# Half-array scores and a stream-transposed maximum in a decoder layer

### What does this kernel compute?

```python
qn = _layernorm(q, qln_g, qln_b)
q_ = qn @ Wq.T
kk = _layernorm(k, kvln_g, kvln_b) @ Wk.T
vv = _layernorm(v, kvln_g, kvln_b) @ Wv.T
...
scores = jnp.einsum('bqhd,bkhd->bhqk', qh, kh) / np.sqrt(DHEAD)
attn = jax.nn.softmax(scores, axis=-1)
y = jnp.einsum('bhqk,bkhd->bqhd', attn, vh).reshape(b, lq, d)
g = jax.nn.sigmoid(qn @ Wg.T + bg)
return y * g @ Wo.T
```

### What does the change do?

- Scores: the contraction of a group of four heads stood on 109 rows (96 of stacked parts, 13 of maxima), with 4 x 100 queries masked per head. Now each head of a group has 25 rows of its own at partitions 0, 32, 64 or 96 (one for minus the maximum, 8 for each of three parts), and the two heads of a half (rows 0 to 56, or 64 to 120) share one matmul of 57 rows, their 2 x 100 queries placed block-diagonally. A score step is four matmuls of 200 columns, in alternate halves of the array's rows, where it was two of 400.
- Maxima: query-head pairs are regrouped in 12 tiles of 32 queries by 4 heads and one rest tile. VectorE transposes the maxima in 32 by 32 blocks, GpSimd subtracts them from the queries' rows and multiplies by a mask; TensorE's transpose (fill "M0") and the 13 rows of maxima are gone.
- Values: the eight value matmuls of a key tile are issued together, every second step; there are four buffers of exponentials. The first maximum unit of a step is issued right behind the score matmuls.
- Loads: keys and queries reach their row places through DRAM. The context of a batch is loaded at step 8 of the period before the one that loaded it until now. The unrolled end of the pipeline has six periods, where it had four.

```diff
+CONTEXT_AT = 8
...
-    RT = -(-QW // P)
-    LASTR = QW - (RT - 1) * P
+    QT32 = N // 32
+    REST = N - 32 * QT32
+    RT = HG * QT32 + 1
     CH = 3
     CHW = [S // CH + (1 if c < S % CH else 0) for c in range(CH)]
     CHO = [sum(CHW[:c]) for c in range(CH)]
     UNITS = RT * CH
-    MROW = 96
-    DEPTH = MROW + RT
+    PARTS = 1 + 3 * DH
+    UNIT = [(tile, c) for cc in range(QT32) for c in range(CH) for tile in (QT32 * r + cc for r in (2, 0, 3, 1))]
+    UNIT += [(RT - 1, c) for c in range(CH)]
...
+    q_dram = nc.dram_tensor("q_dram", (2, P, TOK), F16, kind="Internal").ap()
+    k_dram = nc.dram_tensor("k_dram", (2, 2, P, S), F16, kind="Internal").ap()
+    def heads(part, j):
+        return part.rearrange("(r j d) s -> j d r s", r=HG, d=DH)[j]
+    def sheets(planes, k, j):
+        return planes[32 * j + 1 + DH * k:32 * j + 1 + DH * k + DH, :, :]
...
-                if isinstance(n, int) and n < 4:
-                    wait_past(sp, ctx_normed, n - 1)
-                else:
-                    sp.wait_ge(scored, STEPS * (n - 3))
+                if not isinstance(n, int) or n > 1:
+                    sp.wait_ge(ctx_normed, n - 1)
+                    wait_past(sp, scored, STEPS * (n - 4) + CONTEXT_AT)
...
-            for k, part in enumerate((qhi, qlo, qhi)):
-                for g in range(GR):
-                    sp.dma_start(qrows[32 * k:32 * k + 32, g, :], part[32 * g:32 * g + 32, :]).then_inc(qrows_in, 16)
+            for i, part in enumerate((qhi[:, :], qlo[:, 0:TOK])):
+                sp.dma_start(q_dram[i], part).then_inc(q_stored, 16)
+            sp.wait_ge(planes_set, 1)
+            sp.wait_ge(q_stored, 32)
+            for k, i in enumerate((0, 1, 0)):
+                for j in range(GR):
+                    sp.dma_start(sheets(qrows, k, j), heads(q_dram[i], j)).then_inc(qrows_in, 16)
...
-                ahead = later(batch, 3)
+                if "B" in has:
+                    n, s = num(later(batch, 1)), later(batch, 1)[1]
+                    wait_past(sp, scored, STEPS * (n - 1))
+                    sp.wait_ge(klo_done, KC * (n + 1))
+                    for i, part in enumerate((khi[s], klo[s])):
+                        sp.dma_start(k_dram[s, i], part[:, :]).then_inc(k_stored, 16)
+                    sp.wait_ge(k_stored, 32 * (n + 1))
+                    for k, i in enumerate((0, 0, 1)):
+                        for j in range(GR):
+                            sp.dma_start(sheets(ks[s], k, j)[:, :, 0:S], heads(k_dram[s, i], j)).then_inc(ks_in[s], 16)
+                ahead = later(batch, 4)
                 if not isinstance(batch[0], int) or 2 <= num(ahead) < B:
                     load_context(ahead)
-                if "B" in has:
-                    n, s = num(later(batch, 1)), later(batch, 1)[1]
-                    if isinstance(n, int):
-                        wait_past(sp, scored, STEPS * (n - 1))
-                    sp.wait_ge(klo_done, KC * (n + 1))
-                    for k, part in enumerate((khi, khi, klo)):
-                        for g in range(GR):
-                            sp.dma_start(ks[s][32 * k:32 * k + 32, g, :], part[s][32 * g:32 * g + 32, :])\
-                              .then_inc(ks_in[s], 16)
...
+            def place_max(batch):
+                n, s = num(batch), batch[1]
+                if isinstance(n, int) and n == 0:
+                    pool.wait_ge(qrows_in, 16 * 3 * GR)
+                wait_past(pool, scored, STEPS * (n - 1))
+                pool.wait_ge(max_done, n + 1)
+                full = QT32 * 32
+                src = qrows[:, :, n * N:n * N + N] if isinstance(n, int) else qrows[:, :, bass.ds(n * N, N)]
+                rows = mrow[:, :, :].rearrange("p t i -> p (t i)")
+                nc.gpsimd.tensor_tensor(qless[:, :, full:N], src[:, :, full:N],
+                                        rows[:, HG * full:HG * full + HG * REST].rearrange("p (g i) -> p g i", g=HG),
+                                        ALU.subtract)
+                nc.gpsimd.tensor_tensor(qless[:, :, 0:full], src[:, :, 0:full],
+                                        rows[:, 0:HG * full].rearrange("p (g i) -> p g i", g=HG),
+                                        ALU.subtract).then_inc(max_taken, 1)
+                pool.drain()
+                shape = [P, HG, 2, N]
+                nc.gpsimd.tensor_tensor(qs[s][:, :, :, :], qless[:, :, :].unsqueeze(2).to_broadcast(shape),
+                                        pairmask[:, :].unsqueeze(1).unsqueeze(3).to_broadcast(shape),
+                                        ALU.mult).then_inc(qs_done, 1)
...
-                    for g in range(GR):
-                        src = qrows[:, g, n * N:n * N + N] if isinstance(n, int) else qrows[:, g, bass.ds(n * N, N)]
-                        last = nc.gpsimd.tensor_tensor(
-                            qs[s][0:96, g * GW:g * GW + GW].rearrange("p (h q) -> p h q", h=HG),
-                            repeat(src, 96, HG), widen(stackmask[:, :], 96, N), ALU.mult)
-                    last.then_inc(qs_done, 1)
...
-                    pool.wait_ge(w_read, w_at("M0", n) + 1)
-                    nc.gpsimd.tensor_tensor(qs[s][MROW:DEPTH, :].rearrange("p (c q) -> p c q", q=P),
-                                            repeat(mrow[MROW:DEPTH, :], RT, RT), widen(rowmask[MROW:DEPTH, :], RT, P),
-                                            ALU.mult).then_inc(max_stacked, 1)
-                    pool.drain()
+                    place_max(later(batch, 1))
...
-                        wait_past(act, pv_done, STEPS * n + u - 1)
-                        nc.scalar.activation(pr[h][0:w, :, :, :].rearrange("p g h q -> p g (h q)"), score[h][0:w],
+                        wait_past(act, pv_done, KT * n + u // 2 - 1)
+                        nc.scalar.activation(pr[u % 4][0:w, :, :, :].rearrange("p g h q -> p g (h q)"), score[h][0:w],
                                              ACT.Exp, scale=SCALE).then_inc(exp_done, 1)
...
+            nc.vector.memset(qrows[:, :, :], 0.0)
+            nc.vector.memset(qrest[:, :, :, :], 0.0)
+            nc.vector.memset(mx[:, :, :], 0.0)
+            for s in range(2):
+                last = nc.vector.memset(ks[s][:, :, :], 1.0)
+            last.then_inc(planes_set, 1)
...
+            rest = qhi[:, :].rearrange("p (b q) -> p b q", b=B)[:, :, QT32 * 32:N]
+            for j in range(HG):
+                for g in range(HG):
+                    last = nc.vector.tensor_tensor(qrest[:, :, j, REST * g:REST * g + REST], rest,
+                                                   headmask[:, HG * g + j:HG * g + j + 1].unsqueeze(2).to_broadcast([P, B, REST]),
+                                                   ALU.mult)
+            last.then_inc(qrest_done, 1)
...
-                        rt, c = unit // CH, unit % CH
-                        w = P if rt < RT - 1 else LASTR
+                        tile, c = UNIT[unit]
                         dve.wait_ge(mx_filled, UNITS * n + unit + 1)
-                        nc.vector.reduce_max(mxs[s][0:w, rt, c:c + 1], mxp[unit_slot(s, unit)][0:w, 0:CHW[c]], AXL.X)\
+                        nc.vector.reduce_max(mxs[s][:, tile, c:c + 1], mxp[unit_slot(s, unit)][:, 0:CHW[c]], AXL.X)\
                           .then_inc(mx_reduced, 1)
                         if unit == UNITS - 1:
                             dve.drain()
-                            nc.vector.reduce_max(mx[:, :], mxs[s][:, :, :], AXL.X).then_inc(max_done, 1)
+                            nc.vector.reduce_max(mx[:, :, 0], mxs[s][:, :, :], AXL.X)
+                            dve.drain()
+                            wait_past(dve, max_taken, n)
+                            nc.vector.transpose(mrow[:, :, :].rearrange("p t i -> p (t i)"),
+                                                mx[:, :, :].rearrange("p t i -> p (t i)")).then_inc(max_done, 1)
...
-                if kind == "M":
-                    pe.wait_ge(max_done, n + 1)
-                    last = nc.tensor.matmul(wk[MROW:DEPTH, 0:P], mx[:, :], ident[:, :], start=True, stop=True)
...
-                rt, c = unit // CH, unit % CH
-                w = P if rt < RT - 1 else LASTR
+                tile, c = UNIT[unit]
                 if unit == 0:
+                    if isinstance(n, int) and n == 0:
+                        pe.wait_ge(qrest_done, 1)
                     pe.wait_ge(qbd_done, n + 1)
                     pe.wait_ge(khi_done, KC * (n + 1))
                 wait_past(pe, mx_reduced, UNITS * n + unit - 1)
-                rows = qbd[s][:, :, :].rearrange("p h q -> p (h q)")[:, P * rt:P * rt + w]
-                nc.tensor.matmul(mxp[unit_slot(s, unit)][0:w, 0:CHW[c]], rows, khi[s][:, CHO[c]:CHO[c] + CHW[c]],
-                                 start=True, stop=True).then_inc(mx_filled, 1)
-            def score_step(batch, u):
+                keys = slice(CHO[c], CHO[c] + CHW[c])
+                dst = mxp[unit_slot(s, unit)][:, 0:CHW[c]]
```

(115 more changed lines are left out.)

60 lines of the change are left out of this document (24 added, 36 removed).

### Where does the old version spend its time?

How to read it: one execution, slowest core, us unless ns; L and a number is a source line. 1 busy time by engine, 2 the same in 40 slices (tenths; PEclk the granted TensorE clock), 3 DMA queues, 4 the chain that set the end, 5 groups by cost and what they waited for, 6 DMA issues and landing times.

```text
span 1016.3 us, 21720 instructions
## 1 busy us (share of the span) xinstructions
PE 911.3 (90%) x7093; PEld 414.3 (41%) x7093; DVE 693.2 (68%) x1427; ACT 629.0 (62%) x1072; POOL 642.8 (63%) x751
## 2 busy tenths in 40 slices
PE   6757779999999999999999999999987888998892
PEld 3644333433433433433433433433334344444451
DVE  4577787787777777777777777776546655556644
ACT  3122128678778778778778778776775556666661
POOL 5777856585586586586586587543235466666664
PEclk9657889999999999999999999999999999999997
DMA  5000430203202202202202204101010111111001
GB/s 133 1 1 1 114 81 2 74 2 74 74 2 73 73 0 73 73 6 67 73 13 60 73 20 115 44 14 31 2 51 1 65 64 64 59 37 64 32 1 33
DMA packets 27063, 46.67 MB, mean 46 GB/s; under 512 B 5394, under 2 KB 15354, under 8 KB 27010
## 3 DMA queue, kind: packets, MB, share of 16 engines
q1 hardware_dynamic: 27010, 46.02, 16.7%
HBM read 26.16 MB, written 0.87 MB: 27 GB/s over the span
## 4 chain that ended last, share of the span: by engine, by line
PE 60%; POOL 12%; issue 11%; DVE 7%; ACT 4%; POOLq 2%; DMA 2%; DVEq 1%; SPq 1%; ACTq 0%
PE PS L1461 16%; PE PS L1428 14%; PE PS L1446 14%; POOL hlo L720 7%; PE PS L1297 4%; PE PS L1299 3%; PE PS L1298 3%; DVE mxs L1183 2%; PE PS L1310 2%; POOL wlo L712 1%; POOL tsm L540 1%; PE PS L1363 1%; DVE xe L1217 1%; DMA cb<-comb 1%; ACT exact L771 1%
## 5 line engine op out<-in xcount | busy, mean ns | idle before, releaser
L1183 DVE TENSOR_REDUCE mxs<-PS 128x1 f32<-128x481 f32 (+3 forms) x624 | 397.5, 654 | 127.2 <-PE PS L1428 98.8
L840 ACT ACTIVATE pr<-PS 128x800 f32<-128x800 f32 (+1 forms) x384 | 320.8, 837 | 144.9 <-PE PS L1446 141.6
L1428 PE MATMUL PS<-khi,qbd 128*128 128x481 f16 (+3 forms) x624 | 234.4, 378 | 10.4 <-DVE mxs L1183 10.1
L1461 PE MATMUL PS<-pr,vs 128*18 128x200 f32 x3072 | 205.9, 340 | 3.7 <-ACT pr L840 3.4
L1446 PE MATMUL PS<-qs,ks 109*128 109x400 f16 (+1 forms) x768 | 195.9, 336 | 0.0
L720 POOL TENSOR_TENSOR hlo<-hh,hhi 128x400 f16<-128x400 f32 x128 | 126.9, 1002 | 95.3 <-ACT hhi L902 95.2
L608 POOL TENSOR_TENSOR xlo<-exact,xhi 128x512 f16<-128x512 f32 (+1 forms) x48 | 52.9, 1103 | 138.5 <-ACT exact L763 138.5
L1231 DVE TENSOR_TENSOR hh<-sg,PS 128x400 f32<-128x400 f32 x128 | 72.4, 567 | 95.0 <-ACT sg L909 87.9
L1428 PEld LDWEIGHTS PS<-khi,qbd 128*128 128x128 f16 (+1 forms) x624 | 60.8, 98 | 123.1 <-issue 62.3
L1461 PEld LDWEIGHTS PS<-pr,vs 128*18 128x18 f32 x3072 | 51.8, 96 | 123.9 <-issue 102.3
L909 ACT ACTIVATE sg<-PS 128x400 f32<-128x400 f32 x128 | 63.8, 498 | 47.1 <-PE PS L1299 47.0
(11 more groups left out here) (215 smaller groups left out, 1573.1 us busy)
## 6 DMA issues: line engine op xcount, KB each, us to landing
ks<-khi SPq DMA_DIRECT2D x128, 90.2 KB, 3.1
ct<-in_ctx SPq DMA_DIRECT2D x16, 704.0 KB
ks<-klo SPq DMA_DIRECT2D x64, 90.2 KB, 2.2
cb<-comb SPq DMA_DIRECT2D x6, 800.0 KB, 4.1
wst<-in_L_ffn_Wg SPq DMA_DIRECT2D x8, 256.0 KB, 2.9
wst<-in_L_ffn_Wu SPq DMA_DIRECT2D x8, 256.0 KB, 3.0
wst<-in_L_ffn_Wd SPq DMA_DIRECT2D x8, 256.0 KB, 3.8
cb<-comb SPq DMA_DIRECT2D x2, 600.0 KB, 5.3
```

What stands on the lines that cost most here:

```text
L840: nc.scalar.activation(pr[h][0:w, :, :, :].rearrange("p g h q -> p g (h q)"), score[h][0:w], ACT.Exp, scale=SCALE).then_inc(exp_done, 1)
L1183: nc.vector.reduce_max(mxs[s][0:w, rt, c:c + 1], mxp[unit_slot(s, unit)][0:w, 0:CHW[c]], AXL.X)\
L1428: nc.tensor.matmul(mxp[unit_slot(s, unit)][0:w, 0:CHW[c]], rows, khi[s][:, CHO[c]:CHO[c] + CHW[c]], start=True, stop=True).then_inc(mx_fil ...
L1461: last = nc.tensor.matmul(pvp[32 * c:32 * c + 2 * VW, 2 * N * h:2 * N * (h + 1)], vs[s][:, place:place + 2, :].rearrange("p g i -> p (g i) ...
```

### How fast was the old version?

| what | before |
|---|---|
| median of 3 runs | 1021.05 us (1018.74 to 1024.55) |
| span of the profiled execution | 1016.3 us |
| busy over the span: PE, DVE, ACT, POOL | 90%, 68%, 62%, 63% |
| busy in 450 to 500 us: PE, DVE, ACT, POOL | 49.90, 37.74, 36.77, 31.65 us |
| granted TensorE clock in 450 to 500 us | 1.00 of full |
| chain that ended last | PE 60%, POOL 12%, issue 11%, DVE 7%, ACT 4% |

### Faster or slower?

Slower: a run takes 4.8% more time than it did.

The changed kernel took 1068.88 us (median of 4 runs, 1065.77 to 1073.71), where the kernel before took 1019.89 us in the comparison: a ratio of 1.048, with a 95% interval of 1.044 to 1.052. It is slower by 49 us.

The account below looks back on a forecast made before the run. TensorE was taken to bound the overlapped batches (busy 49.90 of 50 us). From 1021 us, 46 came off (3.1 a batch over about 15 batches) and 3 were added for the opening: 978 us, range 950 to 1008.

Parts of the forecast that it names:

- gain of 46 us: Overlapped batches: 3.1 us saved a batch on TensorE, over about 15 batches.
- a whole batch of slack: Overlapped batches: the loads that now pass through DRAM were said to have this much time to spare.
- 0.17 us a step for the scores: Score pair on TensorE: halves run at once, so its column time of about 0.33 us halves; 4.0 us a batch.
- a third of that back for weight loads: Score steps on TensorE: twice as many weight loads, 98 ns each, take back about a third of the column saving.
- 3.1: TensorE's saving in us a batch: halved score columns less weight loads, plus about 0.4 for the maxima's transpose leaving.
- The opening: Kernel start: VectorE memsets partly in its 10.67 us context wait, 16 small products, queries' round trip; 3 us taken.
- The expert stage: Final stage of the kernel: forecast as untouched by the change.
- The rival: Score halves don't overlap, doubled loads remain, perhaps 2.4 us a batch, plus the opening: about 1050 us; slower had 0.09.

### Why was the prediction wrong?

The forecast was a faster kernel: 978 us, 950 to 1008, with 0.86 on faster. It is 1068.88 us. With TensorE's batch periods alone written out one after the other instead of looped, the changed kernel takes 1022.18 us: the loop cost 47 us of the 49 by which it is slower. What is left without it is a kernel as fast as before, not one that is 42 us faster. So two things were wrong: the sum had no term for TensorE's own code, which was thus put at nothing without a reason, and its gain of 46 us was sized too high.

**The main cause: TensorE's loop no longer stays on the chip.** TensorE's program runs twelve of the batch periods as a loop, six rounds of two periods with five jumps back. Four score matmuls a step where there were two make TensorE's matmuls and weight loads of one round about 1,580, where they were 1,390 (394 and 348 matmuls a period, each with its load). With register and wait instructions the traces list 1,749 a round, where they list 1,568. Before, the queue that brings TensorE's code moved its packets in the first of the six rounds and then none for 390 us; after, it moves nine in each round. At each of the five jumps back TensorE stands still once or twice with nothing that the profile shows to wait for, 3.5 to 7.6 us at a time, 33.0 us in all; the same five jumps left no such gap before. The periods after a jump took 44.7 to 51.7 us, where those between took 37.2, together 54 us more in the profiled execution of 1073.71 us.

What the gaps leave of this goes with the clock. From within each jump's gaps on, the granted clock was at the lower level (1.2 GHz in place of 2.4) for 10 to 17 us, 65 us in all, of which 44 us are work behind or between the gaps. As an estimate from these numbers, 44 us of work at half the clock are 22 us lost, and 33.0 and 22 make about the 54. This shows in the windows view of the changed kernel over one jump. The first line holds two gaps with what lies between, the second the time right behind them, in which TensorE is always busy and slow (stretch and its length, busy us and count of TensorE's matmuls and loads, VectorE, ScalarE and GpSimd, then the granted clock, 0.58 and 0.54):

```profile
397.30:411.40 14.10, 2.56 (x23) 0.91 (x25) 1.80 (x3) 0.84 (x1) 0.00 (x0) 0.58 0.49 86
411.40:417.00 5.60, 5.60 (x40) 2.67 (x39) 2.63 (x4) 3.97 (x7) 1.16 (x1) 0.54 0.17 34
```

The Trainium skill, in "Runtime: NRT & Kernel Launch", section "Instruction fetch mechanics", says that code comes in blocks of 16 KiB, that TensorE's buffer holds 128 KiB or 2048 instructions, and that a taken branch to code that is not there waits for a fetch. The trace agrees on the blocks (1.21 MB in 74 packets) and on the wait (none with the branches written out). It doesn't bear out 2048 as a length that is safe: the changed kernel's round is shorter and did not stay. The same section of the Trainium skill also says that only two such blocks are held; the kernel before, which ran five rounds of at least 1,568 instructions without one fetch, speaks against that for TensorE.

**The transfers made the gaps longer.** I wrote that the loads through DRAM have a whole batch of slack. For the data that is true: nothing waited for keys. But they are issued as a period starts, just when the jump back needs code. Around the jump at 484 us, the records show the stores to DRAM filling the transfer engines (96%) from 485 to 487 us, and TensorE's code packet at 487.3; then the loads at about half of the engines' time from 489 to 500 us, and the next code packet at 496.0. With the key transfers cut to a 45th of their bytes, the gaps shrank from 33.0 to 14.3 us together and the kernel took 1049.15 us.

**The step of the sum that failed: 0.17 us a step for the scores.** I took the column time to be halved, and a third of that back for weight loads, 2.7 us a batch. The columns are halved: matmuls in the two halves start 3 ns apart, and a second pair 96 ns behind the first. But TensorE's other work in a step is on the whole array or, for the values, in column strips of it, so each score step has two edges, and both were left out. The numbers here are medians from traces of the kernel before and of the changed kernel with periods written out and TensorE's old order of work, in which TensorE is busy 256.6 of 257.8 us.

- Behind the scores, 179 ns pass from the last score matmul's start to the next work, against 96 between pairs. From one score step to the next work it is 278 ns, where it was 348: 70 ns a step, 1.7 us a batch, where 2.7 was forecast.
- Ahead of the scores, where a maximum unit (the whole-array product that VectorE reduces) comes before them, their weight load starts 306 ns after the unit's start, where it started after 11 ns, under the unit's columns. The scores then start after 310 ns, where it was 214. At 15 of the 24 steps this takes back 1.0 us a batch.

In the kernel before, the value product has the first of these late loads already: its load starts 296 ns after a maximum unit's start. The Trainium skill, in "TensorEngine Tiling (Array Packing)", section "Key Properties", says that changing the tiling mode drains the engine; both edges fit that, but no run here had scores in halves with halves on both sides, so that the change of mode is the reason is not shown.

The periods agree: 37.8 us before, 36.8 with the old order, so 1.0 us a batch where I had forecast 3.1. In the changed kernel's own order the period is the same, 36.9. There the values, issued eight at a time, take 67.6 us of TensorE's time over seven periods, from start to next start, where they took 78.1 before; but the loads of the maximum units stand idle for VectorE's reductions 35.0 us, where it was 9.2 before and 13.6 with the old order. What then sets the period at 36.9 us was not tested. With all engines' periods written out the kernel is as fast as before (1018.60 us against 1020.02), and the parts of the profiled executions say why: 9.1 us more up to the first of the twelve periods, 10.5 less in them, 0.2 less behind them.

**The opening cost 8.8 us, not 3.** The first looped period starts at 238.53 us, where it started at 229.75. VectorE sets four tensors before it takes the context, one of them (ks) in two copies:

```profile
3.79 2.73 DVE L1007 MEMSET qrows<- 128x3200 uint32 x1 [0.66 <-issue]
...
9.04 5.18 DVE L1011 MEMSET ks<- 128x6144 f16 x1 [1.23 <-issue]
15.45 5.18 DVE L1011 MEMSET ks<- 128x6144 f16 x1 [1.23 <-issue]
20.55 2.35 DVE L1003 BATCH_NORM_STATS2 cstat<-ct 128x6 f32<-128x128 f32 x12
```

The first statistics start at 20.55 us, where they started at 13.79, and this is still seen at the tokens' last norm, at 109.06 against 101.78. I had counted the elements, 21,000, and knew that they had 10.67 us to hide in, but put no duration on them; they fill almost 17 us, waits between them included. The expert stage was forecast rightly: from the start of the last-but-one period to the end it is 332.7 us, where it was 333.8.

**The rival was wrong as well.** My way to a slower kernel, about 1050 us, was that the halves don't overlap. They do. The number was near by accident.

**What stays open.** How long a loop TensorE can hold. By the traces' count of instructions a round, 1,568 stayed in the traced run of the kernel before, and its other runs have times that fit that. A round of 1,621, in the changed kernel with part of its projections left out (1030.36 us), did not stay, with a gap or two at each of five jumps; nor did the changed kernel's 1,749. Some 1,760, in the kernel before with satisfied waits added, cost time in five runs of eleven and none in six. Length alone thus doesn't decide it. Where the loop begins in the 16 KB blocks and how far ahead code is asked for may, but neither was varied. (Counted in the program, all four rounds come out some 70 longer: about 1,640, 1,690, 1,820 and 1,830. No trace shows the difference.)

### What carries over to other kernels?

Count the instructions of a looped program on each engine before they are added to, and look at the profile's row of code packets: if code is brought in once before a change and in every round after it, each jump back can cost microseconds of a standing engine, and the lower clock behind it. Writing the loop out for that one engine gave back 47 us here, with no other change. Look at what bulk transfers are issued as an engine jumps back: here they cost 20 us of the 49 (moving them to another moment was not tried). And cost a matmul in part of the array from the start of the work ahead of it to the start of the work behind it, not by its columns: here the edge ahead of the halves cost 96 ns and the one behind them 83, and halving the columns saved some 170.

### What did the runs show that I had not expected?

- Straight code was free: with TensorE's periods written out, its packets (60, in the pipeline about one every 12 us) went through the same key traffic with no gap over 2 us.
- A standstill after a jump took 2.7 to 3.0 us with the key transfers cut to a 45th of their bytes, and 3.5 to 7.6 us in the changed kernel with all of them.
- A maximum unit's matmul hides the weight load of a whole-array score matmul behind it (load 11 ns after the unit's start), and hides nothing of a half-array one's (306 ns).
- The kernel before, its TensorE loop lengthened by waits that were satisfied all along, fell into two groups of times, 1018.8 to 1024.2 us and 1039.0 to 1060.0 us, as one and the same program.
- Filling 6144 f16 elements a partition took VectorE 5.18 us as f16 and 6400 of them took 2.73 us where the fill went as 3200 uint32: 0.84 and 0.43 ns for each.
